# Projecting 11 of 16 chunks inside the attention program, in four units each

## The chip, the cores and the metric

The kernel runs on one core of a Trainium2 chip. The metric is device time in microseconds (us) of one execution, as the median of three executions. Five engines work side by side, each through its own list of instructions in order, and meet at semaphores: TensorE (PE in the profile, its weight loads PEld), VectorE (DVE), ScalarE (ACT), GpSimd (POOL), and SyncE (SP), which issues all DMA transfers here.

## The reference

One transformer layer in fp32: layer norm, attention with 16 heads of 16 columns over 4 sequences of 2048 tokens, a residual, layer norm, a mixture of 8 experts with the two best kept, a residual. What the change touches is the first half:

```python
q = (x @ Wq.T).reshape(b, n, H, HD).transpose(0, 2, 1, 3)
k = (x @ Wk.T).reshape(b, n, H, HD).transpose(0, 2, 1, 3)
v = (x @ Wv.T).reshape(b, n, H, HD).transpose(0, 2, 1, 3)
q = _rope(q)
k = _rope(k)
add_mask = jnp.where(i[:, None] >= i[None, :], 0.0, NEG).astype(x.dtype)
scores = jnp.einsum('bhqd,bhkd->bhqk', q, k) * SCALE + add_mask
attn = jax.nn.softmax(scores, axis=-1)
out = jnp.einsum('bhqk,bhkd->bhqd', attn, v)
...
x = x + _L0_attn_ref(_layernorm(x, axis=-1), ...)
x = x + _L0_ffn_ref(_layernorm(x, axis=-1), ...)
```

## The kernel before

Three programs run one after another, with a barrier between them: `project`, `attend` and `experts` (a fourth, `attend_unbounded`, is skipped on these inputs). The tokens are cut into 16 chunks of 512, four to a sequence.

`project` takes the chunks in turn through a loop. Of one chunk, DVE makes the statistics of the layer norm and ACT the normed rows; PE turns them (8 transposes, L302); ACT and DVE split the result into a high and a low part in a faster fp32 format (`xnT`, L370 and L474); PE forms Q and K (24 products of 512 columns, L326) and V (24 of 256 columns, L336), each as three products of high and low parts. DVE multiplies Q and K in PSUM by the tables of cosine and sine (L484, L485), DVE (for Q) and POOL (for K) put the rotation together, ACT rounds it to a high part (L375), POOL subtracts to get the low one (L425). SP writes V and the parts to memory (`v_dram`, `parts_dram`), as attention wants them in another layout.

`attend` works through 16 groups, each of four heads of one sequence. A group has 40 steps; a step is one block of 128 keys against one chunk of 512 queries, as two pairs of heads. Steps on the diagonal are narrower: 512, 384, 256 or 128 queries. For each step n, PE forms scores 2n and 2n+1 (L750), each a 128x1024 tile for two heads in two of PSUM's eight banks; there are three such slots (banks 0 to 5), taken in turn. ACT takes the exponential of each tile (L791), POOL masks diagonal tiles (L804), PE multiplies by V into banks 6 and 7 (L765). When a chunk of queries is finished, DVE divides by the sums (L814 to L823) and SP stores it. PE's order is written out by hand:

```python
for n in range(len(steps)):
    if n + 1 < len(steps):
        scores(2 * n + 3)
    if n >= 1:
        outputs(n - 1)
    if n + 2 < len(steps):
        scores(2 * n + 4)
```

so scores(m) waits until the exponential of m - 3 has read the same slot. SP loads the heads of group g + 2 when group g has ended: 12 transfers of 256 KB, each to 16 partitions (L156), and one of 1 MB (L150). `experts` then runs chunk by chunk and is not touched.

Of the kernel before, what the change touches and what calls it, by code (L numbers as in the profile page):

```python
# [13 lines left out]
P = 128  # L14
# [11 lines left out]
R = 3  # L26
# [8 lines left out]
LEAD = 2  # L35

# [23 lines left out]
def layer_kernel(nc, x, wqkv, wo, bo, w1, b1, w2, b2, lowest, cent, wr, cos, sin, tri, causal, head_mask, ident, out):  # L60
    ctx = ExitStack()
    with ctx:
        def sb(name, shape, dt=F32):
            return ctx.enter_context(nc.sbuf_tensor(name, shape, dt))

        def sem(name):
            return ctx.enter_context(nc.semaphore(name))


        parts_dram = nc.dram_tensor("parts_dram", (2, 2, B, D, N), F32, kind="Internal").ap()  # L70
        v_dram = nc.dram_tensor("v_dram", (B, P, NG, NKB, JH * 2 * HD), F32, kind="Internal").ap()
# [5 lines left out]
        ident_sb = sb("ident_sb", [P, P])  # L77
        load_const(nc, ctx, sb, sem, ident, ident_sb)
        bounded = sb("bounded", [1, 1], I32)


        parts_stored = [sem(f"a_parts_stored{u}") for u in range(2)]
        v_stored = [sem(f"a_v_stored{u}") for u in range(2)]
        qkv_loaded = [sem(f"b_qkv_loaded{u}") for u in range(2)]
        with ExitStack() as attention:
            def at_top(name, shape, dt=F32):
                return attention.enter_context(nc.sbuf_tensor(name, shape, dt, side="right"))

            groups = [Heads(at_top, qkv_loaded[0], 0)]
            with ExitStack() as s1:  # L90
                project(nc, s1, x, wqkv, cos, sin, head_mask, ident_sb, bank, parts_dram, v_dram, groups[0],
                        parts_stored, v_stored, bounded)
            groups.append(Heads(at_top, qkv_loaded[1], 1))
            weights = ExpertWeights(sb, sem)
            chunks = ChunkInputs(sb, [sem(f"c_att_loaded{u}") for u in range(2)], x, att_dram)
            with ExitStack() as s2:
                attend(nc, s2, tri, bounded, bank, parts_dram, v_dram, att_dram, groups, chunks, parts_stored, v_stored,
                       weights, (wo, bo, w1, b1, w2, b2, lowest, cent, wr))
            with ExitStack() as s3:
                attend_unbounded(nc, s3, causal, bounded, ident_sb, bank, parts_dram, v_dram, att_dram, groups, chunks)  # L100
        with ExitStack() as s4:
            experts(nc, s4, chunks, weights, ident_sb, bank, out)
# [37 lines left out]
def qk_loads(sp, heads, parts_dram, b, g):  # L140
    for to, picked, q in ((heads.q, QPART, 0), (heads.k, KPART, 1)):
        for side in range(SIDES):
            for r, part in enumerate(picked):
                row = side * ROWS + r * HD
                by_head = parts_dram[part, q, bass.ds(b, 1)].rearrange("o (d g j s) t -> s d (o g) j t", g=NG, j=PAIRS, s=SIDES)
                yield to[row:row + HD, :, :].bitcast(F32), by_head[side, :, bass.ds(g, 1)].rearrange("d o j t -> d (o j) t")


def load_v(sp, heads, v_dram, b, g):
    sp.dma_start(heads.v[:].rearrange("p k j r -> p (k j r)"),  # L150
                 v_dram[bass.ds(b, 1), :, g].rearrange("o p k r -> (o p) (k r)")).then_inc(heads.loaded, 16)


def load_heads(sp, heads, parts_dram, v_dram, b, g):
    for to, source in qk_loads(sp, heads, parts_dram, b, g):
        sp.dma_start(to, source).then_inc(heads.loaded, 16)  # L156
    load_v(sp, heads, v_dram, b, g)


def project(nc, ctx, x, wqkv, cos, sin, head_mask, ident_sb, bank, parts_dram, v_dram, heads, parts_stored,  # L160
            v_stored, bounded):

    def sb(name, shape, dt=F32):
        return ctx.enter_context(nc.sbuf_tensor(name, shape, dt))

    def sem(name):
        return ctx.enter_context(nc.semaphore(name))

    NT = 2 * KD
    w_in = sb("a_w_in", [P, KD, 3 * D])
    w = [sb(f"a_w{i}", [P, KD, 3 * D], F32R) for i in range(2)]
    cos_sb = sb("cos_sb", [P, N])
    sin_sb = sb("sin_sb", [P, N])
    x_sb = [sb(f"a_x{u}", [P, TT, D]) for u in range(2)]
    xn = [sb(f"a_xn{u}", [P, TT, D]) for u in range(2)]  # L180
    xnT = [[sb(f"a_xnT{u}{i}", [P, KD, CH], F32R) for i in range(2)] for u in range(2)]
    stats = sb("a_stats", [P, TT, 6])
    mv = sb("a_mv", [P, TT, 2])
    std = sb("a_std", [P, TT, 1])
    rstd = sb("a_rstd", [P, TT, 1])
    shift = sb("a_shift", [P, TT, 1])
    eps = sb("a_eps", [P, 1])
    cosed = [sb(f"a_cosed{q}", [P, KD, CH]) for q in range(2)]
    sined = [sb(f"a_sined{q}", [P, KD, CH]) for q in range(2)]
    rot = [sb(f"a_rot{u}", [P, NT, CH]) for u in range(2)]  # L190
    parts = [sb(f"a_parts{u}", [P, 2, NT, CH], F32R) for u in range(2)]
    v_sb = [sb(f"a_v{u}", [P, TT, H, 2 * HD]) for u in range(2)]

    head_sb = sb("a_head_mask", [P, D])
    gram = sb("a_gram", [P, NT, KD * P])
    row_sums = sb("a_row_sums", [P, NT])
    limits = sb("a_limits", [P, 3])
    largest = sb("a_largest", [1, 3])
    within = sb("a_within", [1, 2])
# [24 lines left out]
    part_high = sem("a_part_high")  # L224
    part_low = sem("a_part_low")


    LN_STEPS = 2
    STORES = 4

    def over_chunks(body, meanwhile=None):


        def run(eng):
            with eng.Fori(0, B - 1) as b:
                for c in range(NC):
                    body(eng, b, c, NC)
            for c in range(NC):
                body(eng, B - 1, c, NC - 1 - c)
                if meanwhile:  # L240
                    meanwhile(eng, c)
        return run

    def halves(b, c):

        return b * (NC // 2) + c // 2 + 1

    with nc.Block() as block:
        @block.sync
        def _(sp):  # L250
            def load_x(n, u):
                sp.dma_start(x_sb[u][:], x[bass.ds(n * CH, CH), :].rearrange("(t p) d -> p t d", p=P))\
                  .then_inc(x_loaded[u], 16)

            load_x(0, 0)
# [3 lines left out]
            load_x(1, 1)  # L259
            sp.dma_start(head_sb[:], head_mask).then_inc(head_loaded, 16)  # L260
            sp.wait_ge(xn_ready, 1 + LEAD)
            load_x(2, 0)

            def preload(sp, c):

                if c == 0:
                    for u in range(2):
                        sp.wait_ge(parts_stored[u], 16 * STORES * (NC // 2 + 1))
                        sp.wait_ge(v_stored[u], 16 * TT * (NC // 2 + 1))
                if c < 3:  # L270
# [1243 lines left out]
```

## Time and profile before

| | us |
|---|---|
| median of three executions (1808.87 to 1812.82) | 1811.46 |
| the profiled execution | 1809.66 |
| its span, from the first to the last instruction | 1807.9 |
| TensorE busy | 1649.2 |
| ScalarE busy | 1398.7 |
| VectorE busy | 963.3 |
| GpSimd busy | 763.5 |

The stages follow each other in the span: projections from 0 to about 232, the hand-over to attention until 262, attention until about 1288, experts until the end. Busy time is the time in which an engine had an instruction under way; the matmuls' ends are modelled, and a busy PE may be waiting between columns. PEclk is the share of TensorE's full clock that was granted.

### The profile page before, as it was taken

The page shows a single profiled execution, that of the slowest core. Times are in us where ns is not written, and L with a number is a line of the kernel's source. Part 1 is how long each engine was busy: PE and PEld are TensorE (multiplying, and loading weights), DVE is VectorE, ACT ScalarE, POOL GpSimd, SP SyncE. Part 2 cuts the span into 40 slices and gives each one's busy share as a digit, 9 for nine tenths or more (in the row PEclk, how much of TensorE's full clock was granted, in tenths as well). Part 3 has the DMA queues.
Part 4 walks back from the last instruction along what each step waited for, and adds up shares of the span by engine and source line. Part 5 has one row for each costly group of instructions (what it writes and reads, how often), then busy time and mean ns, then how long its engine had stood idle before and what let it go on. Part 6 is the DMA issues. An engine that isn't in the chain of part 4 may idle for free. (4 is left out here: it accounts for less than half of the span.)

```text
span 1807.9 us, 33023 instructions
## 1 busy us (share of the span) xinstructions
PE 1649.2 (91%) x11815; PEld 883.8 (49%) x11815; DVE 963.3 (53%) x1737; ACT 1398.7 (77%) x1836; POOL 763.5 (42%) x779
## 2 busy tenths in 40 slices
PE   6787829999999999999999999999579999999998
PEld 5566703333333333333333333333258888888887
DVE  6889905333243333423333243333358888878787
ACT  3444429999999999999999999999545656565553
POOL 2555614333333333333333333433346555555552
PEclk9989959999999999999999999999779999999999
DMA  3888997426525633642762464260011212121201
GB/s 139 288 267 286 263 267 120 57 53 105 74 56 84 102 48 61 103 67 57 138 100 42 70 103 60 52 103 7 11 47 36 70 35 70 35 70 35 70 12 36
DMA packets 105948, 167.15 MB, mean 92 GB/s; under 512 B 10940, under 2 KB 72548, under 8 KB 97380
## 3 DMA queue, kind: packets, MB, share of 16 engines
q1 hardware_dynamic: 105828, 165.57, 42.6%
q8 instruction: 73, 1.20, 0.3%
q14 instruction: 47, 0.39, 0.1%
HBM read 98.41 MB, written 67.11 MB: 92 GB/s over the span
## 5 line engine op out<-in xcount | busy, mean ns | idle before, releaser
L791 ACT ACTIVATE b_probs<-bank 128x1024 f32<-128x1024 f32 (+3 forms) x1280 | 1016.5, 986 | 7.4 <-PE bank L750 1.7
L804 POOL TENSOR_TENSOR b_probs<-b_probs,b_tri 128x256 f32<-128x256 f32 x512 | 371.1, 739 | 649.5 <-ACT b_probs L791 649.4
L765 PE MATMUL bank<-b_probs,b_v 128*32 128x512 f32 (+3 forms) x5120 | 601.8, 542 | 1.6 <-POOL b_probs L804 1.6
L750 PE MATMUL bank<-b_q,b_k 48*128 48x512 f32 (+3 forms) x2560 | 494.8, 444 | 53.2 <-issue 35.2
L750 PEld LDWEIGHTS bank<-b_q,b_k 48*128 48x128 f32 x2560 | 229.4, 184 | 587.2 <-ACT b_probs L791 492.4
L814 DVE COPY b_o<-bank 128x512 f32<-128x512 f32 x64 | 44.2, 691 | 630.1 <-PE bank L765 629.4
L1296 POOL TENSOR_TENSOR c_hid<-c_hid 128x512 fp32r<-128x512 f32 x128 | 165.4, 1294 | 193.6 <-ACT c_hid L1243 193.5
L1438 DVE SCALAR_TENSOR_TENSOR c_acc<-bank,c_gates,c_acc 128x256 f32<-128x256 f32 x448 | 191.8, 473 | 66.2 <-PE bank L1151 66.2
L1240 ACT ACTIVATE c_hid<-bank,c_b 128x512 f32<-128x512 f32 x128 | 88.3, 690 | 166.1 <-PE bank L1140 165.5
L819 DVE RECIPROCAL b_sums<-b_sums 128x512 f32<-128x512 f32 x64 | 214.6, 3353 | 2.2
L1140 PE MATMUL bank<-c_xnT,c_w 128*128 128x512 f32 x768 | 203.5, 402 | 8.0 <-DVE c_xnT L1338 8.0
L1151 PE MATMUL bank<-c_w,c_hid 128*128 128x256 f32 x1536 | 208.3, 285 | 0.0
L1151 PEld LDWEIGHTS bank<-c_w,c_hid 128*128 128x128 f32 x1536 | 194.7, 189 | 10.2 <-issue 3.1
L765 PEld LDWEIGHTS bank<-b_probs,b_v 128*32 128x32 f32 x5120 | 100.8, 108 | 145.0 <-issue 98.1
L1140 PEld LDWEIGHTS bank<-c_xnT,c_w 128*128 128x128 f32 x768 | 137.4, 191 | 35.2 <-issue 7.1
L326 PE MATMUL bank<-a_xnT,a_w 128*128 128x512 f32 x384 | 104.9, 427 | 28.9 <-DVE a_xnT L474 25.0
L425 POOL TENSOR_TENSOR a_parts<-a_rot,a_parts 128x1024 fp32r<-128x1024 f32 x32 | 76.8, 2400 | 84.8 <-ACT a_parts L375 84.8
L326 PEld LDWEIGHTS bank<-a_xnT,a_w 128*128 128x128 f32 x384 | 75.9, 204 | 47.5 <-DVE a_xnT L474 23.2
L375 ACT CAST a_parts<-a_rot 128x1024 fp32r<-128x1024 f32 x32 | 33.6, 1049 | 76.2 <-DVE a_rot L489 35.7
L1243 ACT CAST c_hid<-c_hid 128x512 fp32r<-128x512 f32 x128 | 79.4, 621 | 4.1
L823 DVE TENSOR_TENSOR b_on<-b_o,b_sums 128x512 f32<-128x512 f32 x64 | 60.6, 947 | 2.2
L364 ACT ACTIVATE a_xn<-a_x,a_shift,a_rstd 128x256 f32<-128x256 f32 x64 | 33.2, 589 | 35.7 <-DVE a_shift L468 35.7
(115 smaller groups left out, 1152.0 us busy)
## 6 DMA issues: line engine op xcount, KB each, us to landing
parts_dram<-a_parts SPq DMA_DIRECT2D x64, 512.0 KB, 4.5
b_q<-parts_dram SPq DMA_DIRECT2D x96, 256.0 KB, 9.1
b_k<-parts_dram SPq DMA_DIRECT2D x96, 256.0 KB, 18.4
v_dram<-a_v SPq DMA_DIRECT2D x64, 256.0 KB, 3.0
b_v<-v_dram SPq DMA_DIRECT2D x16, 1024.0 KB, 24.9
a_x<-x SPq DMA_DIRECT2D x16, 512.0 KB, 5.6
att_dram<-b_on SPq DMA_DIRECT2D x256, 32.0 KB, 1.7
c_att_sb<-att_dram SPq DMA_DIRECT2D x16, 512.0 KB, 4.8
```

The lines of the kernel that those rows point to most:

```text
L326: mm = pe.matmul(bank[:, 2 + t, :], w[a][:, k, t * P:(t + 1) * P], xnT[u][z][:, k, :], start=(k + i == 0), stop=(k == KD - 1 and i == 2))
L750: mm = pe.matmul(slot(m)[:, side, off:CH], k_sb[g % 2][of, m % PAIRS, kb * P:(kb + 1) * P], q_sb[g % 2][of, m % PAIRS, c * CH + off:(c + 1 ...
L765: mm = pe.matmul(bank[2 * HD * j:2 * HD * (j + 1), 6 + half[g, c], off:CH], v_sb[g % 2][:, kb, j, :], probs[(2 * n + j // 2) % PB][:, j % ...
L791: nc.scalar.activation(probs[m % PB][:, :, off:CH], slot(m)[:, :, off:CH], ACT.Exp, scale=1.0 / HD).then_inc(probs_ready, 1)
L804: nc.gpsimd.tensor_tensor(probs[m % PB][:, :, off:off + P], probs[m % PB][:, :, off:off + P], tri_sb[:], ALU.mult).then_inc(probs_masked, 1)
L819: nc.vector.reciprocal(sums[:], sums[:]).then_inc(norm_step, 1)
L1140: mm = pe.matmul(bank[:, e % 2, :], w1_sb[a][:, k, e, :], xnT[u][z][:, k, :], start=(k + i == 0), stop=(k == KD - 1 and i == 2))
L1151: mm = pe.matmul(bank[:, Y_BANKS[m % 3], (t % 2) * D:(t % 2 + 1) * D], hid[a][:, e, t * P:(t + 1) * P], w2_sb[z][:, e, :], start=(i == 0), ...
L1240: nc.scalar.activation(hid32[e % HB][:], bank[:, e % 2, :], ACT.Gelu, bias=b1_sb[:, e:e + 1])\
L1243: nc.scalar.copy(hid[0][:, e, :], hid32[e % HB][:]).then_inc(hid_high, 1)
L1296: nc.gpsimd.tensor_tensor(hid[1][:, e, :], hid32[e % HB][:], hid[0][:, e, :].bitcast(F32), ALU.subtract).then_inc(hid_ready, 1)
L1438: ins = nc.vector.scalar_tensor_tensor(out=acc[u][:, t], in0=bank[:, Y_BANKS[m % 3], (t % 2) * D:(t % 2 + 1) * D], scalar=gates[u][:, t, e ...
```

## The change

`project` and `attend` become one program with one list of instructions per engine. Five chunks (`AHEAD`) are projected first, as before, now without a loop. The other 11 (`LATER`) are projected one per group of attention, in four units at fixed steps of the group: the transposes, all of Q, all of K, all of V. A unit takes the next PSUM slot in the same ring of three as the scores do (`ring_order`); scores that come three places after a unit wait until DVE has read it. The work that ACT did for these chunks goes to DVE (normed rows, high part of `xnT`, copying V) and POOL (square root, both rotations, high and low parts). Single buffers serve them, the ones of even chunks.

SP now loads the heads of group 0 in two halves: the first (keys and queries of chunks 0 and 1) before it stores chunk 3, the second once chunk 3 is stored, and only then the input of chunk 5, the first of the later ones. Group 1 is loaded when chunk 4 is stored. The expert weights are loaded in group 11 and prepared by DVE in groups 12 and 13; the expert inputs are loaded near the end of attention. The check that scores are bounded sits inside attention; its branch is needed by SP alone.

The diff, cut:

```diff
+AHEAD = 5
+TURN, QUERIES, KEYS, VALUES = range(4)
+UNIT_AT = {4: TURN, 12: QUERIES, 21: KEYS, 32: VALUES}
+UNITS = len(UNIT_AT)
+LATER = NCH - AHEAD
+def place(n):
+    return (n + TT) // STEPS, (n + TT) % STEPS
+def ring_order(steps):
+    ring = [(True, m) for m in range(3)]
+    for n in range(len(steps)):
+        for m in (2 * n + 3, 2 * n + 4):
+            if m < 2 * len(steps):
+                ring.append((True, m))
+        i, at = place(n)
+        if at in UNIT_AT and i < LATER:
+            ring.append((False, i * UNITS + UNIT_AT[at]))
+    return ring
...
@@ SP
+            for n in range(AHEAD):
+                u = n % 2
+                if n == 3:
+                    all_stored(1)
+                    load_heads(sp, groups[0], parts_dram, v_dram, 0, 0, first_loaded, slice(0, NKB // 2))
+                if n == 4:
+                    all_stored(3)
+                    load_heads(sp, groups[0], parts_dram, v_dram, 0, 0, groups[0].loaded, slice(NKB // 2, NKB))
+                if n + 3 < AHEAD:
+                    sp.wait_ge(xn_ready, done(n + 1))
+                    load_x(n + 3, x_sb[1 - u], x_loaded[1 - u])
+                if n + 1 == AHEAD:
+                    sp.wait_ge(xn_ready, done(n))
+                    load_x(AHEAD, x_sb[0], f_x_loaded)
+                sp.wait_ge(v_ready, done(n))
+                store_v(n, v_sb[u], v_stored[u])
...
@@ PE
+            def slot_free(r):
+                if r >= 3:
+                    of_scores, j = ring[r - 3]
+                    if of_scores:
+                        pe.wait_ge(probs_ready, j + 1)
+                    else:
+                        pe.wait_ge(unit_read, j + 1)
+                elif r >= 1:
+                    pe.wait_ge(qk_read[r - 1], AHEAD + 1)
...
+            def unit(i, kind):
+                j = i * UNITS + kind
+                to = unit_slot(j)
+                slot_free(ring_at[False, j])
+                if kind == TURN:
+                    pe.wait_ge(f_xn_ready, i + 1)
+                    for k in range(KD):
+                        for t in range(TT):
+                            mm = pe.transpose(to[:, k, t * P:(t + 1) * P], xn[0][:, t, k * P:(k + 1) * P], ident_sb[:])
+                elif kind == VALUES:
+                    for t in range(TT):
+                        mm = v_rows(to[:, t // 2, t % 2 * D:(t % 2 + 1) * D], t, 0)
+                else:
+                    pe.wait_ge(unit_read, i * UNITS + TURN + 1)
+                    for t in range(KD):
+                        mm = qk_column(to[:, t, :], KD * (kind - QUERIES) + t, 0)
+                mm.then_inc(unit_summed, 1)
...
+            for n in range(len(steps)):
+                if n + 1 < len(steps):
+                    scores(2 * n + 3)
+                if n >= 1:
+                    outputs(n - 1)
+                if n + 2 < len(steps):
+                    scores(2 * n + 4)
+                i, at = place(n)
+                if at in UNIT_AT and i < LATER:
+                    unit(i, UNIT_AT[at])
...
@@ POOL
+            def rotated(i, q):
+                pool.wait_ge(unit_read, i * UNITS + (QUERIES, KEYS)[q] + 1)
+                nc.gpsimd.tensor_tensor(rot[0][0][:, 0], cosed[0][:, 0], sined[0][:, 1], ALU.subtract)
+                nc.gpsimd.tensor_tensor(rot[0][0][:, 1], cosed[0][:, 1], sined[0][:, 0], ALU.add).then_inc(f_rot_ready, 1)
...
+                nc.gpsimd.tensor_copy(parts[0][q][:, 0], rot[0][0][:]).then_inc(f_part_high, 1)
+                pool.wait_ge(f_part_high, 2 * i + q + 1)
+                nc.gpsimd.tensor_tensor(parts[0][q][:, 1], rot[0][0][:], parts[0][q][:, 0].bitcast(F32),
+                                        ALU.subtract).then_inc(f_part_low, 1)
...
@@ DVE
+            def unit(i, kind):
+                j = i * UNITS + kind
+                of = unit_slot(j)
+                dve.wait_ge(unit_summed, j + 1)
+                if kind == TURN:
+                    nc.vector.tensor_copy(xnT[0][0][:], of).then_inc(f_xnT_high, 1)
+                    dve.wait_ge(f_xnT_high, i + 1)
+                    nc.vector.tensor_tensor(xnT[0][1][:], of, xnT[0][0][:].bitcast(F32), ALU.subtract).then_inc(unit_read, 1)
+                elif kind == VALUES:
...
+                    nc.vector.tensor_copy(v_sb[0][:, :, :, 0:HD], of.rearrange("p a (t h d) -> p (a t) h d", t=2, h=H))\
+                      .then_inc(unit_read, 1)
+                else:
...
+                    dve.wait_ge(f_rot_ready, 2 * i + q)
+                    nc.vector.tensor_tensor(cosed[0][:], of, table(cos_sb), ALU.mult)
+                    nc.vector.tensor_tensor(sined[0][:], of, table(sin_sb), ALU.mult).then_inc(unit_read, 1)
```

With `place`, a group's step 4 is a diagonal of 256 queries of the group before it, 5 a full step, 6 one of 128, 7 full; 12 is a diagonal of 256, 13 full, 14 of 128, 15 and the next four full; 20 to 22 are 512, 512 and 384, 23 full, 24 of 256, 25 full, 26 of 128; 32 is of 256, 33 full, 34 of 128, 35 and those after it full.

## Rows read from the trace of the kernel before

**Rows 1.** Stages: us, busy (x) of PE, PEld, DVE, ACT, POOL; PEclk, DMA share, GB/s.
```profile
0.00:232.00 232.00, 170.47 (x915) 142.57 (x915) 193.85 (x282) 102.42 (x161) 112.42 (x68) 0.95 0.80 247
...
262.00:1288.00 1026.00, 1006.68 (x7672) 329.60 (x7670) 372.72 (x328) 1017.02 (x1281) 371.46 (x513) 1.00 0.47 76
```

**Rows 2.** A full step on PE in order of time: start, us, [idle before <-releaser].
```profile
703.54 0.19 PEld L750 LDWEIGHTS bank<-b_q,b_k 48*128 48x128 f32 x2 [0.84 <-ACT b_probs L791]
703.95 0.19 PEld L750 LDWEIGHTS bank<-b_q,b_k 48*128 48x128 f32 x2 [0.22 <-ACT b_probs L791]
704.38 0.16 PEld L765 LDWEIGHTS bank<-b_probs,b_v 128*32 128x32 f32 x8 [0.25 <-issue]
704.38 1.07 PE L765 MATMUL bank<-b_probs,b_v 128*32 128x512 f32 x8
705.38 0.19 PEld L750 LDWEIGHTS bank<-b_q,b_k 48*128 48x128 f32 x2 [0.84 <-ACT b_probs L791]
```

**Rows 3.** PE, weight loads and ACT around a narrow diagonal step; ACT's last two.
```profile
727.82 0.44 PE L750 MATMUL bank<-b_q,b_k 48*128 48x128 f32 x4
728.20 0.64 PE L765 MATMUL bank<-b_probs,b_v 128*32 128x256 f32 x8
...
728.76 0.19 PEld L750 LDWEIGHTS bank<-b_q,b_k 48*128 48x128 f32 x2 [0.41 <-ACT b_probs L791]
729.00 0.19 PEld L750 LDWEIGHTS bank<-b_q,b_k 48*128 48x128 f32 x2
729.43 0.16 PEld L765 LDWEIGHTS bank<-b_probs,b_v 128*32 128x32 f32 x8 [0.24 <-ACT b_probs L791]
...
729.31 1.02 ACT L791 ACTIVATE b_probs<-bank 128x1024 f32<-128x1024 f32 x1
...
1285.72 0.66 ACT L791 ACTIVATE b_probs<-bank 128x256 f32<-128x256 f32 x2
```

**Rows 4.** PE in order of time over one chunk of the projections.
```profile
184.55 1.09 PE L302 MATMUL bank<-ident_sb,a_xn 128*128 128x128 f32 x8 [1.59 <-ACT a_xn L364]
185.40 3.01 PE L326 MATMUL bank<-a_xnT,a_w 128*128 128x512 f32 x12
188.25 3.03 PE L336 MATMUL bank<-a_w,a_xnT 128*128 128x256 f32 x24
```

**Rows 5.** DVE in order of time: the two products that read Q or K.
```profile
182.31 1.21 DVE L484 TENSOR_TENSOR a_cosed<-bank,cos_sb 128x1024 f32<-128x1024 f32 x1
183.45 1.20 DVE L485 TENSOR_TENSOR a_sined<-bank,sin_sb 128x1024 f32<-128x1024 f32 x1
```

**Rows 6.** A group of instructions, 60 to 230 us: busy, mean ns, idle before.
```profile
L425 POOL TENSOR_TENSOR a_parts<-a_rot,a_parts 128x1024 fp32r<-128x1024 f32 x26 | 62.5, 2405 | 43.7 <-ACT a_parts L375 43.7
```

**Rows 7.** SP's issues; landing of L289 (70:75) and L156 (340:380); page's part 6.
```profile
74.12 0.97 SPq L252 DMA_DIRECT2D a_x<-x  x1
...
343.96 2.75 SPq L156 DMA_DIRECT2D b_q<-parts_dram  x6
346.75 2.75 SPq L156 DMA_DIRECT2D b_k<-parts_dram  x6
...
DMA to landing us min/median/max: 3.5/4.3/6.1
...
DMA to landing us min/median/max: 4.4/13.1/22.0
...
b_v<-v_dram SPq DMA_DIRECT2D x16, 1024.0 KB, 24.9
```

**Rows 8.** In order of time: the sixth exponential (second here); a layer norm.
```profile
266.14 1.98 ACT L791 ACTIVATE b_probs<-bank 128x1024 f32<-128x1024 f32 x2
...
1314.26 1.40 DVE L1351 BATCH_NORM_STATS2 c_stats<-c_x 128x6 f32<-128x256 f32 x4
...
1316.54 1.03 POOL L1280 TENSOR_TENSOR c_rstd<-c_var_eps,c_minus_half 128x4 f32<-128x4 f32 x1 [4.43 <-DVE c_var_eps L1361]
...
1317.61 0.73 DVE L1367 TENSOR_SCALAR c_xn<-c_x,c_mv,c_rstd 128x256 f32<-128x256 f32 x2 [1.15 <-POOL c_rstd L1280]
```

More of the change, by code:

```diff
@@ new lines, in layer_kernel @@
+        first = (nc.sbuf_base + 31) // 32 * 32
+        last = nc.sbuf_usable_end // 32 * 32
+        sb("kept", [P, (KEPT + 64) // 4])
+        kept = Area(nc, first, first + KEPT)
+        ident_sb = kept("ident_sb", [P, P])
+        load_const(nc, ctx, sb, sem, ident, ident_sb)
+        bounded = kept("bounded", [1, 1], I32)
+        projection = kept.offset
+        weights = ExpertWeights(kept, sem)
+        weights.inputs(kept)
+        chunks = ChunkInputs(Area(nc, weights.inputs_at, first + KEPT), [sem(f"c_att_loaded{u}") for u in range(2)], x,
+                             att_dram)
@@ L171, in sem, with attend @@
+def attend(nc, ctx, kept, area, x, wqkv, cos, sin, head_mask, tri, ident_sb, bank, bounded, parts_dram, v_dram, att_dram,
+           chunks, weights, weight_sources):
     def sem(name):
@@ L185, in project @@
[L185 to L195, printed above, removed]
@@ L228, in project @@
     LN_STEPS = 2
     STORES = 4
[L231 to L246, printed above, removed]
+    steps = step_order()
+    first_of, last_of = {}, {}
@@ L295, in _ @@
+            sp.wait_ge(gram_step, 8)
+            with where(sp, bounded, 1):
+                sp.wait_ge(weights.low_ready, 1)
+                for k in range(2):
+                    sp.wait_ge(o_stored[k], 16 * JH * (NC * NG // 2))
+                for n in range(2):
+                    chunks.load(sp, n, n)
+            store_chunk(len(finished) - 1)
+            for k in range(2):
+                sp.wait_ge(o_stored[k], 16 * JH * len(finished) // 2)
         @block.tensor
@@ L348, in _ @@
+            outputs(len(steps) - 1)
         @block.scalar
@@ new lines, in _ @@
+            root(0)
+            pool.wait_ge(tri_loaded, 16)
+            for n in range(len(steps)):
+                _, c, kb = steps[n]
+                if on_diagonal[n]:
+                    off = first_column(c, kb)
+                    for m in (2 * n, 2 * n + 1):
+                        pool.wait_ge(probs_ready, m + 1)
+                        nc.gpsimd.tensor_tensor(probs[m % PB][:, :, off:off + P], probs[m % PB][:, :, off:off + P],
+                                                tri_sb[:], ALU.mult).then_inc(probs_masked, 1)
+                i, at = place(n)
+                if at == 15 and i < LATER:
+                    rotated(i, 0)
+                if at == 35 and i + 1 < LATER:
+                    root(i + 1)
+                if at == 36 and i < LATER:
+                    rotated(i, 1)
+                if at == 19 and i == LATER + 1:
+                    weights.root(nc, pool)
@@ new lines, in _ @@
+            later_statistics(0)
+            later_normed(0)
+            for n in range(len(steps)):
+                if n - 1 in finished_at:
+                    normalise(finished_at[n - 1])
+                i, at = place(n)
+                if at in UNIT_AT and i < LATER:
+                    unit(i, UNIT_AT[at])
+                if i == 0 and at == 6:
+                    bound()
+                if at == 33 and i + 1 < LATER:
+                    later_statistics(i + 1)
+                if at == 39 and i + 1 < LATER:
+                    later_normed(i + 1)
+                if at == 20 and i == LATER + 1:
+                    weights.highs(nc, dve)
+                if at == 20 and i == LATER + 2:
+                    weights.lows(nc, dve)
@@ L653, in sb, with attend_unbounded @@
+            normalise(len(finished) - 1)
+    return groups
+def attend_unbounded(nc, ctx, causal, bounded, ident_sb, bank, parts_dram, v_dram, att_dram, heads, chunks):
     def sb(name, shape, dt=F32):
```

846 lines of the change are left out of this document (455 added, 391 removed).

## The prediction

> **What bounds the kernel now.** I read the stages first, then the weight loads of PE in order of time, then the few places where ACT runs dry. In the projections no engine is full: PE is busy 170 of 232 us, DVE 194, and the DMA engines work at a share of 0.80 [rows 1]. In attention ACT is busy 1017 of 1026 us [rows 1]: one exponential ends behind the other, and a full step of two takes 705.38 - 703.54 = 1.84 us, 0.92 each [rows 2]. That is the bound, and the change adds nothing to ACT there. The question is how far PE is from being a second bound. PE's busy time of 1007 us can't tell. The order of its weight loads can: from the start of a step's outputs to the next scores it takes 704.38 to 705.38 = 1.00 us (the 0.84 that the row puts down to ACT is the time in which the outputs' products stream, 1.07 with their modelled end), and two scores back to back take 728.76 to 729.43 = 0.67 [rows 2, 3]. So PE needs 1.67 of the 1.84 us, and the 0.2 us that it waits for ACT in front of the second scores [rows 2] is all that it has. A unit of 3 us can't be slipped into that.
>
> **What is removed.** Chunks 5 to 15, the barrier and the load of the first heads leave the front. Today the sixth exponential starts at about 267.05 (266.14 and one exponential later) [rows 8]. I take the sixth because in the new order PE issues scores 0 to 4 and then the first TURN unit, which needs chunk 5 loaded and normed; everything behind it waits. So the term is the time of that unit.
>
> SP's own queue sets it. Up to chunk 2's last store nothing changes: SP is done at 74.1, where today it issues an input, and the store lands 6.1 us behind its issue, at about 79 [rows 7]. Behind that the transfers stand in line. A whole load of heads is issued at 344.0 and its last part lands 24.9 us behind an issue at 349.5, at 374.4, so 30.4 us, of which 2.3 are latency (the first lands 4.4 us after its issue, the twelve then every (349.1 + 22.0 - 348.4) / 11 = 2.06) [rows 7]: 28 us of the queue, 14 for a half. Chunk 3's stores are 3 MB; in the projections the share of 0.80 moved 247 GB/s [rows 1], which is 3.2 us per MB of a full queue, so 10 us. Hence: 79 + 14 + 10 = 103, chunk 3 is stored; SP waits for that, issues the second half (2.3 us of latency), 14 more: 119.5; chunk 5's input comes behind it, 0.5 MB, 1.6 us: 121. Then DVE's statistics up to the root 1316.54 - 1314.26 = 2.3, POOL's root 1.0, norming 4 x 0.36 = 1.4 [rows 8], and hops of semaphores, 0.3: 126. The unit itself 0.85 [rows 4], to the next exponential 0.55 [rows 3], up to 1 us more at a half clock after the pause: **128.5**. Removed: 267.05 - 128.5 = **138.5 us**. The first five exponentials run earlier and cost nothing. A 4 KB piece of a half load may cost as much as an 8 KB piece does now, which no row shows: from 14 us up to 28 for each half, so this term lies between 110 and 146 (the latter if chunk 3's stores overlap the loads); I take the value by bytes, as the stores' pieces are small too and move at twice the rate.
>
> **What is added beside attention.** By rows 4 a chunk's units hold PE for 0.85 (TURN), 2.85 (Q), 2.85 (K) and 2.9 (V, 24 products; its 3.03 has a tail): 9.45 us, 104 for eleven chunks. What ACT loses is not that sum. It has at most two tiles in hand when a unit starts, and then the ring bites: scores three places behind the unit wait for DVE's reading, and all outputs stand behind them on PE. I follow Q at step 12. Let 0 be the end of the first exponential of step 13. The unit starts at 0.2 (slot free, PE through with the scores before), PE is free at 3.1. ACT has had a full tile (to 0.92) and one of 128 queries (0.28, the second of the last row of rows 3) and is dry at 1.2. Scores to the end of a full exponential on a dry ACT take 728.76 to 729.31 + 1.02, 1.57 us, and 0.8 less for 128 queries [rows 3]: the next ends at 3.85 in place of 1.47, **2.4 lost**. Outputs of 256 queries (scores 0.19, then 0.56 [rows 3]) hold PE until 3.87; the next scores end in an exponential at 5.44, 0.5 later than ACT would manage (which has 0.2 of idle there today): **0.5**. The scores behind them have the unit's slot three places back: unit's end 3.2, DVE's two products 182.31 to 184.65 = 2.34 [rows 5], two hops 0.15: 5.7, exponential's end 7.27 in place of 6.36: **0.9**. The outputs follow only then (0.43 + 1.00 [rows 2]) and delay one more tile: **0.5**. Then PE is ahead again. Q: 4.3 us.
>
> The same walk at the other places: K at 21 (tiles in hand of 384 and 512 queries, neighbours of 256) 2.0 + 0.3 + 0.8 + 0.7 = 3.8; V at 32, as Q, but DVE reads once, 1.2 as one product of rows 5, and nothing waits for it: 2.4 + 0.5 + 0.2 = 3.1; TURN at 4, 0.85 on PE, but DVE's copy and subtraction read the same size, 1.2 each by rows 5, with a wait between: 0.4 + 0.5 + 0.9 + 0.5 = 2.3. A group loses **13.5 us**, eleven 148.5; 0.9 of the first TURN is in the term above: **147.6 us**. Below, the price is bounded by PE's room: 28 full steps x 0.17 = 4.8 us of a group's 1026 / 16 = 64 [rows 1 to 3] taken off 9.45: 4.7 a group, 51 us. Above, by nothing that I can name but POOL, next.
>
> **Edits that I cost at nothing, and their cover.** POOL: rotations, copy and subtraction; the subtraction is 2.4 us, the rotations half the size twice, 2.4; no row has POOL's copy of such a tile, between 0 and the 2.4 of an operation with two inputs [rows 6]. So up to 7.2 us, from Q's reading at 5.7 to 13, and the next masks are due at step 20, later than 16; behind K's, at 36, there are four full steps and half a step 35, 8 us. If that fails, outputs wait for masks and a unit costs up to 1.5 more, 16 us in all. DVE: attention uses it 373 of 1026 us [rows 1], the units add some 12 us a group, and `normalise` (steps 7, 15, 27, 35) lies away from the units' reads. SP: a group's load takes 30 of 64 us and the new stores 10, and the next group's load is issued at step 11, 30 steps ahead of need; its waits for parts fall where POOL is long done. Group 1's load, behind chunk 4's stores, ends near 165, wanted at about 195. The expert inputs are issued some 9 us before attention ends, 2 MB, and would cost 5 us if late. The weights move to a DVE that has room. The check on `bounded` costs PE three transposes.
>
> **The sum.** 1809.66 - 138.5 + 147.6 = 1818.8 us against the profiled execution, which is 1.8 below the median: 1820 for a median.
>
> **The rivals.** (1) *ACT loses only what PE is held.* If PE's queue hides part of the hand-over between units and scores, or the room that PE has (0.17 a full step) is in hand before each unit, DVE's reading no longer ends last and a group loses about 9.5: 1809.7 - 138.5 + 104 = 1775 (median 1777), faster. For it: PE's room is real, and my walk charges four small losses to each unit. Against it: the room is capped by the ring, as scores can't run more than three tiles ahead. It decides at a group's loss of 12.6 us. (2) *The front ends later.* Half loads that cost by piece, or an SP held at a full queue, put chunk 5's input 20 to 28 us later: 1842. Against: nothing but that the stores move small pieces well. (3) *PE has room.* Weight loads fill 330 of attention's 1026 us, 32% [rows 1]; if PE's free time were of that order the units would vanish beside ACT: 1809.7 - 138.5 = 1671, or 1723 with the lower bound above.
>
> The Trainium skill (Perfetto Trace Analysis, Identifying the Most-Contended Engine) says to judge TensorE's headroom by the share of its weight loads, and not by matmul busy time. By that rule the third rival would be the likely one; the 1.00 us from outputs to scores without a wait speaks against it here.
>
> **How the numbers follow.** My forecast 0.55, between 1800 and 1835; (1) 0.25; (2) 0.13; (3) 0.07. The range leaves out (3) and the tails: 1768 to 1848. A measurement can tell 0.2% of this kernel from no change, so same means 1808 to 1815: 0.12 of the forecast's chance, 0.02 of it below. Faster: 0.25 + 0.07 + 0.02 = 0.34; slower: 0.41 + 0.13 = 0.54. The likeliest case's own range is 1800 to 1835.
>
> **What would show it.** In the new profile: the first TURN at 126 to 128 with PE idle before it on DVE and the input's landing; groups with units about 77.5 us apart (loads of heads), groups 11 to 15 at 64; ACT idle about 150 us between there, with PE's scores as the releaser; DVE's second product of Q and K followed at once by scores; the experts' stage unchanged. I am wrong if groups with units come in under 74, or if the first TURN is not near 127.

## The result, and the profile of the changed kernel

| | before | changed |
|---|---|---|
| median, us (range, runs) | 1810.16 (1807.51 to 1812.82, 4) | 1828.01 (1827.55 to 1830.06, 4) |
| profiled execution, its span | 1809.66, 1807.9 | 1827.71, 1825.6 |
| sixth exponential starts | 267.05 | 123.37 |
| last exponential ends | 1286.38 | 1303.28 |
| from there to the end of the span | 521.5 | 522.3 |

The changed kernel takes 1.0103 times as long as before (95% interval 1.0091 to 1.0115): slower by 1%, where 1820 was predicted. The front is 143.7 us shorter, attention from the sixth exponential on is 160.6 us longer (1303.28 - 123.37 against 1286.38 - 267.05), the experts are as they were: -143.7 + 160.6 + 0.8 = +17.7, the difference of the two spans.

Stages of the changed kernel, as [rows 1]: the pause and attention. The columns are those of that group.
```profile
93.00:123.00 30.00, 3.93 (x14) 2.43 (x14) 3.69 (x14) 4.75 (x6) 1.02 (x1) 0.50 0.99 259
123.00:1304.00 1181.00, 1132.10 (x8269) 419.10 (x8271) 513.15 (x540) 1026.25 (x1275) 515.01 (x611) 0.99 0.51 99
```
ACT is no longer full: 1026 of 1181 us, where it was 1017 of 1026. PE is busy 1132 of 1181. In the pause the DMA engines run at a share of 0.99 and hardly anything else does: this is a wait for transfers.

The front in order of time (start, us, [idle before <-releaser]), SP's issues first, then DVE, PE and ACT; it answers to [rows 7, 8].
```profile
99.16 2.67 SPq L163 DMA_DIRECT2D b_q<-parts_dram  x6
105.40 0.43 SPq L465 DMA_DIRECT2D a_x<-x  x1
...
115.98 1.41 DVE L960 BATCH_NORM_STATS2 f_stats<-a_x 128x6 f32<-128x256 f32 x4 [33.20 <-DMA a_x<-x]
...
90.90 1.65 PE L654 MATMUL bank<-b_q,b_k 48*128 48x512 f32 x6 [10.80 <-DMA b_v<-v_dram]
120.67 1.94 PE L688 MATMUL bank<-ident_sb,a_xn 128*128 128x128 f32 x8 [24.81 <-DVE a_xn L977]
...
123.37 1.02 ACT L786 ACTIVATE b_probs<-bank 128x1024 f32<-128x1024 f32 x1 [25.61 <-PE bank L654]
```
The first half of the heads has landed at 90.90, SP's wait for chunk 3's stores ends at 99.16, the second half and chunk 5's input are there at 115.98, and TURN follows at 120.67. The sum had 93, 103, 121 and 126 for these four: each of the three transfers up to the landing was 1 to 2 us faster than taken. From the input's landing to the exponential it takes 7.4 us (7.5 in the sum). SP's queue sets the front, as predicted; the size was 5 us off.

Groups of attention, from the first exponential of their step 0 to that of the next group: group 3 with units, group 14 without, and group 14 of the kernel before. The last line is from the waits over the whole span of the changed kernel (us, times, longest).
```profile
348.29:426.38 78.09, 74.23 (x540) 28.89 (x536) 36.13 (x41) 64.79 (x81) 36.06 (x41) 1.00 0.54 109
1170.46:1234.30 63.84, 62.75 (x484) 20.59 (x480) 22.94 (x20) 63.52 (x82) 23.02 (x32) 1.00 0.48 75
...
1153.49:1217.36 63.87, 62.75 (x484) 20.59 (x480) 22.92 (x20) 63.52 (x82) 23.10 (x32) 1.00 0.47 75
...
ACT b_probs L786 <- PE bank L654: 175.8, 157, 25.6
```
78.09 against 63.84 us: 14.25 us for the four units of a chunk, and ACT's busy time is the same within 1.3 us. Groups 1 to 10 take 78.1 each (79.3 in groups 2, 5 and 8); before, every group took 63.87.

The unit of Q in group 1: selected lines of PE, DVE and ACT in order of time, to be read beside [rows 3 to 5].
```profile
215.12 3.02 PE L590 MATMUL bank<-a_xnT,a_w 128*128 128x512 f32 x12
218.17 1.22 DVE L1005 TENSOR_TENSOR a_cosed<-bank,cos_sb 128x1024 f32<-128x1024 f32 x1 [5.76 <-PE bank L590]
218.44 0.38 ACT L786 ACTIVATE b_probs<-bank 128x256 f32<-128x256 f32 x1 [2.45 <-PE bank L654]
219.31 1.21 DVE L1006 TENSOR_TENSOR a_sined<-bank,sin_sb 128x1024 f32<-128x1024 f32 x1
219.44 1.02 ACT L786 ACTIVATE b_probs<-bank 128x1024 f32<-128x1024 f32 x1 [0.62 <-PE bank L654]
220.58 0.50 PE L654 MATMUL bank<-b_q,b_k 48*128 48x512 f32 x2 [1.18 <-DVE a_sined L1006]
221.13 1.02 ACT L786 ACTIVATE b_probs<-bank 128x1024 f32<-128x1024 f32 x1 [0.67 <-PE bank L654]
222.55 1.94 ACT L786 ACTIVATE b_probs<-bank 128x1024 f32<-128x1024 f32 x2 [0.40 <-PE bank L654]
```
The unit starts at 215.12 and holds PE until 218.06, when the weights of the next scores are loaded. ACT is dry for 2.45 us, until 218.44. DVE reads the unit to 220.5 (218.17 to 219.31, then 1.21 more); the scores three places behind the unit wait for it (1.18 on `a_sined`) and start at 220.58; ACT idles 0.62, 0.67 and 0.40 once more. The walk in the prediction had 2.4, 0.5, 0.9 and 0.5.

### The profile page after: what moved, and what is told of

It is laid out like the page before. It is cut to its first block and busy times, and to the rows that moved or that the text cites. A ratio compares the mean times of both kernels' runs of the same rounds, so it can differ in the third digit from the quotient of the medians.

```text
span 1825.6 us, 32549 instructions
## 1 busy us (share of the span) xinstructions
PE 1666.1 (91%) x11815; PEld 881.0 (48%) x11815; DVE 975.9 (53%) x1770; ACT 1343.4 (74%) x1725; POOL 829.0 (45%) x835
## 5 line engine op out<-in xcount | busy, mean ns | idle before, releaser
L786 ACT ACTIVATE b_probs<-bank 128x1024 f32<-128x1024 f32 (+3 forms) x1280 | 1030.9, 963 | 179.3 <-PE bank L654 175.8
L654 PE MATMUL bank<-b_q,b_k 48*128 48x512 f32 (+3 forms) x2560 | 514.8, 448 | 58.8 <-DVE a_sined L1006 20.9
L1005 DVE TENSOR_TENSOR a_cosed<-bank,cos_sb 128x1024 f32<-128x1024 f32 x22 | 26.9, 1225 | 165.0 <-PE bank L590 165.0
L590 PE MATMUL bank<-a_xnT,a_w 128*128 128x512 f32 x384 | 97.5, 404 | 7.4 <-DVE a_xnT L891 3.8
L590 PEld LDWEIGHTS bank<-a_xnT,a_w 128*128 128x128 f32 x384 | 70.5, 190 | 25.3 <-DVE a_xnT L891 4.2
L1022 DVE TENSOR_TENSOR b_on<-b_o,b_sums 128x512 f32<-128x512 f32 x64 | 72.3, 1129 | 4.8 <-DMA att_dram<-b_on 2.7
L987 DVE CAST a_xnT<-bank 128x1024 fp32r<-128x1024 f32 x11 | 13.5, 1224 | 85.8 <-PE bank L688 85.8
L1326 PE MATMUL bank<-c_wo,c_att 128*128 128x256 f32 x384 | 53.2, 289 | 2.9 <-POOL c_att L1504 2.9
```

Source lines behind the costliest of these rows:

```text
L590: mm = pe.matmul(to, w[a][:, k, t * P:(t + 1) * P], xnT[u][z][:, k, :], start=(k + i == 0), stop=(k == KD - 1 and i == 2))
L654: mm = pe.matmul(scores_slot(m)[:, side, off:CH], k_sb[g % 2][of, m % PAIRS, kb * P:(kb + 1) * P], q_sb[g % 2][of, m % PAIRS, c * CH + off ...
L786: nc.scalar.activation(probs[m % PB][:, :, off:CH], scores_slot(m)[:, :, off:CH], ACT.Exp, scale=1.0 / HD).then_inc(probs_ready, 1)
```

## The experiments

Each was run beside the kernel before on one chip; the ratios are to it. The changed kernel was not run again beside them: the kernel before had 1809.2 to 1809.7 us in these runs and 1810.2 in the first, so a difference to the changed kernel is good to about 2 us. Two theories stood against each other at first: the walk of the prediction (PE's holding, then DVE's reading in front of the scores three places behind, then the outputs behind these), and the first rival, that ACT loses only what PE is held.

**Reading the unit once.**
```
-  nc.vector.tensor_tensor(cosed[0][:], of, table(cos_sb), ALU.mult)
-  nc.vector.tensor_tensor(sined[0][:], of, table(sin_sb), ALU.mult).then_inc(unit_read, 1)
+  nc.vector.tensor_tensor(cosed[0][:], of, table(cos_sb), ALU.mult).then_inc(unit_read, 1)
```


> The units of Q and K leave out DVE's product with the sines (the rotation then takes old sines); PE's products and everything else stay. Theory (scores three places behind a unit wait for DVE's reading, and all outputs behind them): Q and K lose 0.9 less each in the second place and up to 0.5 less behind it, 2.3 to 2.9 us a group, 25 to 32 in all, and with the waits of PE the half clock behind them in groups 2, 5 and 8 goes too (3.5 us): 1793 to 1800 us. Rival (ACT loses only what PE is held by the products): nothing changes, 1828 us.

Measured: 1809.39 us, ratio 1.0001 (0.9989 to 1.0012), 18.6 under the changed kernel. Group 3:
```profile
341.99:418.02 76.03, 74.00 (x540) 28.81 (x536) 33.88 (x39) 64.57 (x81) 35.98 (x41) 1.00 0.56 112
264.84:341.99 77.15, 75.23 (x540) 29.09 (x536) 33.56 (x39) 64.58 (x82) 35.99 (x41) 0.98 0.55 110
```
A group loses 2.1 us less (76.03), though PE is held as long as ever: behind Q in group 1 ACT's first two waits are as they were (2.46 and 0.62 us), and those of 0.67 and 0.40 are gone. That speaks against the first rival, which had 0, and for the walk, which had 2.3 to 2.9. The whole is 9 us over the expectation, mostly for another reason, in the second row: group 2 takes 77.15 at a mean granted clock of 0.98. Five groups of this kernel lose 1.1 to 2.2 us in this way, 7.9 in all, and not none as I had expected; three do in the changed kernel (last section).

**One product in place of three.**
```
-  mm = qk_column(to[:, t, :], KD * (kind - QUERIES) + t, 0)
+  mm = qk_column(to[:, t, :], KD * (kind - QUERIES) + t, 0, PRODUCTS[:1])
```
and the same for V.

> The units of Q, K and V leave out two of their three products (high by high only), so each holds PE about 1.0 us in place of 2.9; DVE reads as much as before. Theory: the first stretch in which ACT is dry falls from 2.2 to 2.7 us to about 0.6, what lies behind it (reading, outputs) stays: 3 x 1.9 = 5.7 us a group less, 63 in all, 1765 us. Rival (DVE's reading ends last, PE's products are hidden beside it): under 1 us a group, 1817 to 1828 us.

Measured: 1773.18 us, ratio 0.9800 (0.9784 to 0.9817), 54.8 under the changed kernel.
```profile
332.95:405.49 72.54, 68.68 (x508) 23.92 (x504) 36.15 (x41) 64.81 (x82) 36.09 (x41) 1.00 0.58 117
258.36:332.95 74.59, 70.83 (x508) 24.36 (x504) 36.16 (x41) 64.90 (x82) 36.08 (x41) 0.95 0.57 113
...
211.49 0.38 ACT L786 ACTIVATE b_probs<-bank 128x256 f32<-128x256 f32 x1 [0.60 <-PE bank L654]
```
Group 3 takes 72.54, 5.55 less; 5.7 was expected. So each us by which PE is held less comes back in full, and reading alone doesn't set the loss. The last row is ACT behind Q in group 1: its first wait falls from 2.45 to 0.60 us, and the three later ones stay (0.62, 0.67, 0.40). Most of the 8 us over the expectation is the clock again: groups 2, 4, 5, 8 and 9 are 1.1 to 2.3 us longer, 9.7 in all, as group 2 at 0.95. Both parts of the walk are there, and each stays when the other shrinks.

**The same units in other places.** Issued between the scores and the outputs of the steps with 128 queries:
```
-UNIT_AT = {4: TURN, 12: QUERIES, 21: KEYS, 32: VALUES}
+UNIT_AT = {6: TURN, 14: QUERIES, 26: KEYS, 34: VALUES}
...
                     scores(2 * n + 3)
+                if at in UNIT_AT and i < LATER:
+                    unit(i, UNIT_AT[at])
                 if n >= 1:
                     outputs(n - 1)
                 if n + 2 < len(steps):
                     scores(2 * n + 4)
-                if at in UNIT_AT and i < LATER:
-                    unit(i, UNIT_AT[at])
```


> The same four units, each issued between the scores and the outputs of the four steps of 128 queries (6, 14, 26, 34), behind which two or more full steps follow. Theory: ACT has two full tiles in hand or nearly so, and DVE's reading is over before a scores needs the unit's place: TURN loses about 0.9, Q, K and V about 2.9 each, 9.7 a group in place of 14.2, and PE has no wait long enough to lose its clock: 1828 - 11 x 4.5 - 3.5 = 1775 us. Rival (ACT loses what PE is held, wherever the unit stands): 1828 us.

Measured: 1768.65 us, ratio 0.9772 (0.9755 to 0.9788), 59.4 under the changed kernel. Group 3, and the unit of Q in group 1:
```profile
331.41:404.59 73.18, 71.56 (x540) 28.32 (x536) 35.09 (x41) 63.94 (x81) 35.95 (x41) 1.00 0.59 116
...
208.93 3.03 PE L591 MATMUL bank<-a_xnT,a_w 128*128 128x512 f32 x12
212.88 0.73 PE L655 MATMUL bank<-b_q,b_k 48*128 48x512 f32 x4
213.14 1.22 DVE L1007 TENSOR_TENSOR a_sined<-bank,sin_sb 128x1024 f32<-128x1024 f32 x1
213.43 1.02 ACT L787 ACTIVATE b_probs<-bank 128x1024 f32<-128x1024 f32 x1 [2.68 <-PE bank L655]
```
The same products hold PE for the same 2.95 us (208.93 to 211.88), but ACT idles once, 2.68 us, and not four times: when it comes to the place behind the unit, DVE has read it. A group takes 73.18, 9.3 over one without units, which is what PE is held (9.45). The first rival's price was right, then, for units in these places, and wrong for those of the change. Its sum is 1775 for the profiled execution, and this one took 1769.08: up to the start of group 1 it is 9 us shorter than in that sum (185.1 against 323.2 - 138.5 + 9.45 = 194.2), and the weights take 3.6 back in groups 12 and 13 (below).

**Chunk 5's input earlier.** `load_x(AHEAD, ...)` with its wait is moved from behind the second half of the heads to the front of `if n == 4: all_stored(3)`.

> SP issues chunk 5's input ahead of its wait for chunk 3's stores and of the second half of the heads. Theory: the first TURN no longer waits for it; the exponentials up to step 4 (five more) run beside the loads, and the second half of the heads, 1.6 us later for the input ahead of it, is what ends last: the exponential of step 5 comes 10 to 12 us earlier, 1817 us (1812 to 1822). Rival (the transfers' queue is the bound whatever stands first in it): 1825 to 1830 us.

Measured: 1814.65 us, ratio 1.0033 (1.0021 to 1.0046), 13.4 under the changed kernel.
```profile
92.75 0.88 SPq L465 DMA_DIRECT2D a_x<-x  x1
...
101.24 1.41 DVE L960 BATCH_NORM_STATS2 f_stats<-a_x 128x6 f32<-128x256 f32 x4 [18.20 <-DMA a_x<-x]
...
108.64 1.02 ACT L786 ACTIVATE b_probs<-bank 128x1024 f32<-128x1024 f32 x1 [10.88 <-PE bank L654]
115.92 4.26 ACT L786 ACTIVATE b_probs<-bank 128x1024 f32<-128x1024 f32 x5 [1.27 <-PE bank L654]
...
115.38 0.73 PE L654 MATMUL bank<-b_q,b_k 48*128 48x512 f32 x4 [1.05 <-DMA b_v<-v_dram]
```
The input lands at 101.24, 14.7 us earlier, and the sixth exponential moves by as much, to 108.64. At 115.38 the scores of chunk 2 wait 1.05 us for the second half of the heads. So 1 us of the 14.7 is given back, and the order in SP's queue was worth the rest.

**The experts' weights elsewhere.** In the changed kernel groups 12 and 13 take 64.5 and 66.8 us, though they have no units. DVE, POOL, PE and a stretch of 2 us with its granted clock (0.50) in group 13, POOL in group 12, and two groups of POOL's instructions in attention of the kernel before (busy, mean ns):
```profile
1134.94 2.28 DVE L230 TENSOR_TENSOR c_w<-c_w_in,c_w 128x2048 fp32r<-128x2048 f32 x1
1137.14 2.82 DVE L231 TENSOR_TENSOR c_w<-c_w_in,c_w 128x2048 fp32r<-128x2048 f32 x1
...
1136.81 5.34 POOL L850 TENSOR_TENSOR b_probs<-b_probs,b_tri 128x256 f32<-128x256 f32 x4 [9.11 <-ACT b_probs L786]
...
1140.60 1.07 PE L674 MATMUL bank<-b_probs,b_v 128*32 128x512 f32 x8 [1.53 <-POOL b_probs L850]
...
1142.33 1.93 PE L674 MATMUL bank<-b_probs,b_v 128*32 128x512 f32 x8
...
1143.00:1145.00 2.00, 2.00 (x16) 0.59 (x12) 0.00 (x0) 1.26 (x3) 0.00 (x0) 0.50 1.07 127
...
1070.82 3.08 POOL L247 TENSOR_TENSOR c_cent_s<-c_cent_n,c_cent_half 8x1 f32<-8x1 f32 x1 [7.59 <-DVE c_cent_n L220]
...
L804 POOL TENSOR_TENSOR b_probs<-b_probs,b_tri 128x256 f32<-128x256 f32 x512 | 371.1, 739 | 649.5 <-ACT b_probs L791 649.4
L616 POOL TENSOR_TENSOR c_cent_s<-c_cent_n,c_cent_half 8x1 f32<-8x1 f32 x1 | 0.6, 552 | 7.2 <-DVE c_cent_n L591 7.2
```
Four masks take 5.34 us, 1.34 in the mean in place of 0.74 before, while DVE subtracts weights, and the outputs wait 1.53 us for them. The mean hides that one mask of the four takes most: one by one they take 1.00, 2.77, 0.91 and 0.77 us, and that of 2.77 (1137.78 to 1140.55) runs beside the whole rest of the subtraction of 2.82. Behind the wait the granted clock falls to its lower level, as in the last section, and the next outputs but one take 1.93 us: of the 2.9 us that group 13 loses, 1.5 are this, for in the kernel that reads once the same wait (1.52) is followed by no fall, and the group takes 65.3. POOL's root of eight numbers takes 3.08 us beside DVE's casts, in place of 0.55 before. The edit splits DVE's work into pieces (`wo` and `w1` in one, `w2` and `b2` in the next) at steps 18 and 38, and moves the root behind the masks of step 34:
```
...
-  if at == 20 and i == LATER + 1: weights.highs(nc, dve)
-  if at == 20 and i == LATER + 2: weights.lows(nc, dve)
+  if at == 18 and i == LATER + 1: weights.highs(nc, dve)
+  if at == 38 and i == LATER + 1: weights.more_highs(nc, dve)
+  if at == 18 and i == LATER + 2: weights.lows(nc, dve)
+  if at == 38 and i == LATER + 2: weights.more_lows(nc, dve)
+  if at == 18 and i == LATER + 3: weights.centers(nc, dve)
```


> The experts' weights are prepared by DVE in pieces at steps 18 and 38 of groups 12 to 14, where POOL has no masks, and POOL's root stands behind the masks of step 34. Theory (masks and the root on POOL are drawn out beside DVE's operations on these weights, and outputs wait for them): 0.6 us in group 12 and 2.9 in group 13 come back, 1824.5 us. Rival (the loss at steps 23 to 25 of these groups has another cause): 1828 us.

Measured: 1824.70 us, ratio 1.0082 (1.0068 to 1.0095). The first two masks of the same steps:
```profile
1137.12 1.68 POOL L855 TENSOR_TENSOR b_probs<-b_probs,b_tri 128x256 f32<-128x256 f32 x2 [9.12 <-ACT b_probs L791]
```
The first is still drawn out (0.99 us, and 0.72 for the second), but no output waits for them, and the root takes 0.55. Groups 12 and 13 take 63.84 each, as those beside them, and 3.3 us come back.

**Half units.** Q, K and V in two halves each, with seven units a chunk; the part of `normalise` behind its copy is put off to steps 8, 17, 28 and 36:
```
+UNIT_AT = {(6, BETWEEN): (TURN, 0), (7, AT_END): (QUERIES, 0), (15, AHEAD_OF_SCORES): (QUERIES, 1),
+           (18, AHEAD_OF_SCORES): (VALUES, 0), (27, AHEAD_OF_SCORES): (KEYS, 0),
+           (35, AHEAD_OF_SCORES): (KEYS, 1), (38, AHEAD_OF_SCORES): (VALUES, 1)}
+REST_AT = (8, 17, 28, 36)
...
-  for t in range(KD):
-      mm = qk_column(to[:, t, :], KD * (kind - QUERIES) + t, 0)
+  mm = qk_column(to[:, 0, :], KD * (kind - QUERIES) + part, 0)
...
+  if left and (at in REST_AT or i >= LATER):
+      divided(left.pop(0))
```


> Q, K and V in halves of 1.43 us of PE, so seven units a chunk: TURN at step 6 between scores and outputs, Q at 7 and 15, V at 18 and 38, K at 27 and 35; what follows normalise's copy is put off by one or two steps (8, 17, 28, 36) so that it doesn't stand ahead of a reading on DVE. Theory: ACT has two full tiles in hand, 1.84 us, so a half unit costs it about 0.7 to 1.2 in place of 2.9 for a whole one in the best place: TURN 0.9 + 2 x 0.8 (between outputs and scores: K) + 4 x 1.2 + 0.75 of every group = 8.0 to 8.5 us a group, 1.5 to 2 under the kernel with whole units between scores and outputs: 1747 to 1752 us. Rival (PE's own time is the bound, 9.45 a group less the little that it has to spare, and the cut only adds hand-overs): 1768 us or more.

Measured: 1750.73 us, ratio 0.9675 (0.9660 to 0.9690), 18 under the kernel with whole units in the better places. Lengths and places changed together here; what each is worth alone no run shows.

**Half units, input early, weights in pieces.**

> The kernel with half units, and with chunk 5's input issued early (13 us when alone) and the weights in pieces (3.5 us expected). Theory (the three lie in different stretches and add): 1749 - 13 - 3.5 = 1733 us. Rival (with the first TURN at step 6 the input's arrival was hidden anyway, and the second half of the heads ends last in both): 1746 us.

Measured: 1737.96 us, ratio 0.9604 (0.9590 to 0.9619): 12.8 less, where 16.5 would be the sum. Group 3:
```profile
317.08:388.53 71.45, 69.69 (x538) 26.98 (x536) 37.86 (x46) 64.84 (x80) 36.10 (x42) 1.00 0.59 119
...
116.01 0.49 PE L671 MATMUL bank<-b_q,b_k 48*128 48x512 f32 x2 [3.76 <-DMA b_v<-v_dram]
```
A group takes 71.45, 7.6 over one without units, and PE is busy in 69.69 of it. The second row is in front: there PE waits 3.76 us for the second half of the heads, so a part of the gain from the early input is hidden, as the rival said, though not all of it: group 1 starts 9.6 us earlier than with half units alone (174.1 against 183.7), where the early input had brought 13.6 to the changed kernel. The weights, too, had less to give: groups 12 and 13 lost 2.1 us with half units, and 3.6 in the changed kernel.

**What a late reading costs.** The kernel with half units, but all of `normalise` at once at steps 7, 15, 27 and 35 again (`if left:` in place of the condition above).

> The kernel with half units, in which DVE does all of normalise at once again at steps 7, 15, 27 and 35 (6 us each), ahead of the readings of the half units at 7, 15, 27 and 35. Theory (scores three places behind a unit wait for DVE's reading, and DVE works in order): the readings come 4 to 5 us late, 3.5 to 4.3 us lost four times in a group, 16 to 17 in all, 180 to 190 us: 1930 to 1940 us, and more where PE loses its clock in these waits. Rival (only PE's holding costs, DVE has room): 1751 us.

Measured: 1993.32 us, ratio 1.1017 (1.0972 to 1.1061). DVE and PE behind the half unit of Q at step 7:
```profile
215.66 3.35 DVE L1034 RECIPROCAL b_sums<-b_sums 128x512 f32<-128x512 f32 x1
219.66 0.69 DVE L1018 TENSOR_TENSOR a_cosed<-bank,cos_sb 128x512 f32<-128x512 f32 x1
220.26 0.68 DVE L1019 TENSOR_TENSOR a_sined<-bank,sin_sb 128x512 f32<-128x512 f32 x1
...
221.00 0.44 PE L666 MATMUL bank<-b_q,b_k 48*128 48x384 f32 x2 [2.73 <-DVE a_sined L1019]
223.66 1.93 PE L686 MATMUL bank<-b_probs,b_v 128*32 128x512 f32 x8
```
DVE comes to the unit without a pause at 219.66, behind the reciprocal of 3.35 us and the rest of `normalise`; the scores wait 2.73 us for its reading, and the outputs at 223.66 then take 1.93 us, those of a half clock. 180 to 190 us were expected for this, and it is 243, half clock included; how much of it is the clock stays open. No product was added: it is the order on DVE, and what its waits bring with them.

**The second half of the heads in two quarters**, on top of the fastest kernel so far:
```
-  load_heads(sp, groups[0], parts_dram, v_dram, 0, 0, groups[0].loaded, slice(NKB // 2, NKB))
+  for loaded, c in ((second_loaded, 2), (groups[0].loaded, 3)):
+      load_heads(sp, groups[0], parts_dram, v_dram, 0, 0, loaded, slice(c * TT, (c + 1) * TT))
```


> The fastest of the kernels so far (half units, input early, weights in pieces); in front the second half of the first heads is loaded in two quarters with a semaphore each, so that chunk 2's comes first. Theory (a piece costs by its bytes): the quarter lands 6 to 7 us earlier, ACT's wait of 6.8 us at step 9 of group 0 goes: 1731 us. Rival (these pieces of 2 KB cost as much as those of 4 KB): no change, 1738 us, or up to 7 us more if the last quarter is late at step 20.

Measured: 1731.67 us, ratio 0.9569 (0.9553 to 0.9585). The eleventh exponential, chunk 2's first, starts at 113.16 with 0.34 us of idle before it:
```profile
113.16 1.03 ACT L810 ACTIVATE b_probs<-bank 128x1024 f32<-128x1024 f32 x1 [0.34 <-PE bank L675]
```
The last transfer of the first quarter is issued at 106.65 and lands 3.1 to 3.7 us later, some 6 us ahead of the 116.0 at which the half was there. So pieces of 2 KB cost by their bytes here; this is the fastest kernel of the case, 4.3% under the kernel before.

**Seven chunks ahead in place of five** (`AHEAD = 7`, otherwise as changed).

> Seven chunks projected ahead and nine beside attention, in whole units as in the changed kernel. Theory (the change trades a chunk in front for 14.2 us of lost time of ACT; the transfers' queue, full up to the sixth exponential, takes about 13 us more for each chunk): 1828 + 2 x 13.2 - 2 x 14.2 - 1 or 2 us of half clock = 1824 us. Rival (the pause of 25.6 us of ACT in front is filled by the two chunks): 1800 us.

Measured: 1819.01 us, ratio 1.0054 (1.0039 to 1.0069).
```profile
141.13 1.02 ACT L786 ACTIVATE b_probs<-bank 128x1024 f32<-128x1024 f32 x1 [5.24 <-PE bank L654]
```
The sixth exponential comes at 141.13, 17.8 us later for two chunks, and group 1 starts 19.7 us later (210.58 against 190.93): 9 to 10 each and not 13.2, as ACT's pause is 5.24 us in place of 25.61. The balance of the change is seen in this: with whole units in their places a chunk costs 14.2 beside attention and, for these two, 9 to 10 ahead of it.

## Why the prediction was near, point by point

- **The bound.** ACT was the bound, and PE the second one: right. The room that the order of the weight loads gave (0.17 a full step) was the one to reckon with. The rule of the Trainium skill (Perfetto Trace Analysis, Identifying the Most-Contended Engine), by which the share of weight loads tells TensorE's headroom (beside the share of peak arithmetic, which no view here gives), does not hold in attention: in the changed kernel's group 3 the share is 37% (28.89 of 78.09 us), and yet each us that PE's products took away or gave back in these places was ACT's.
- **The front.** 143.7 us in place of 138.5, from three transfers that were each 1 to 2 us faster than the bytes by the rows of before. The mechanism was as told, the half clock after the pause too: the first TURN takes 1.94 us, where the sum had 0.85 and up to 1 more.
- **The units.** By ACT's ends less the durations of its exponentials, TURN costs 2.6, Q 4.4, K 3.9, V 3.35, 14.2 a group (2.3, 4.3, 3.8, 3.1 and 13.5 in the sum). All four places of the walk are in the rows of Q, and taking away a reading or two products takes away its own part. Over groups 0 to 10 this gives 153.6 us (142.2 in groups 1 to 10, and 11.4 in group 0, whose TURN lies in front) in place of 147.6.
- **The first rival** (1775) was wrong for the change, but its size is right where the unit stands well: the walk's small losses belong to the places, not to the units. I had seen that the place decides (K at 21, with other tiles in hand, had another price), and not asked which place would be the best.
- **Edits costed at nothing.** SP's queue, group 1's load, the experts' input and POOL's rotations were hidden as told. The weights on DVE were not: 0.6 and 2.9 us in groups 12 and 13, of which some 2 are the waits for POOL and 1.5 the clock behind one of them. The step that failed is "the weights move to a DVE that has room": it looked at DVE's queue, and not at POOL beside it. The Trainium skill (SBUF — State Buffer, Who interferes with whom) says that a DVE instruction with two inputs in SBUF holds up a GpSimd one that reads SBUF, and that casts can too. The mask of 2.77 us and the root of 3.08 agree with it, and moving DVE's work away brought the time back.
- **What was not in the sum.** 3.5 us of half clock in groups 2, 5 and 8, and the 1.5 in group 13.
- **The signs.** The first TURN starts at 120.67, where 126 to 128 was named and one not near 127 was to count against the prediction: this sign was missed, by the 5 us of the front. Groups with units are 78.1 us apart (77.5), groups 11, 14 and 15 take 63.8 and 12 and 13 64.5 and 66.8 (64 for all five); ACT's idle time with PE as the releaser is 175.8 us in all, 150 without the pause of 25.6 (150); behind DVE's second product the scores follow at once, and the experts' stage is the same.

Together: -5.2 for the front, +6.0 for the units, +3.4 for the weights, +3.5 for the clock, +0.8 behind attention and +0.4 outside the span make 8.9, the distance from the sum (1818.8) to the profiled execution (1827.71). That the first two cancel but for 0.8 us is luck: they have nothing to do with each other.

## What to carry to other kernels

Work that is slipped into the queue of an engine beside a saturated one costs three times over: the time that it holds the queue, the reading of its result if that guards a place in a ring, and what stands in order behind the two. So choose its place by what the saturated engine has in hand there, cut it to that length, and see that the engine that reads it has nothing long queued ahead. Before moving a small job to an engine with room, look at which other engine works at its memory in the same us.

## What the hardware showed that was not expected

Behind some of PE's waits of 1.2 us for `a_sined` the granted clock falls to the lower level. Stretches of 1 us in group 2 (PE to POOL, then PEclk, DMA share, GB/s), and the outputs in them:
```profile
298.00:299.00 1.00, 0.33 (x2) 0.19 (x2) 0.62 (x1) 0.55 (x1) 0.30 (x1) 1.00 1.14 131
299.00:300.00 1.00, 1.00 (x10) 0.20 (x8) 0.00 (x0) 0.76 (x1) 1.00 (x2) 0.51 0.94 123
...
301.00:302.00 1.00, 1.00 (x8) 0.49 (x4) 0.00 (x0) 0.17 (x1) 0.94 (x2) 0.50 1.01 131
302.00:303.00 1.00, 1.00 (x14) 0.48 (x12) 0.24 (x1) 1.00 (x2) 0.92 (x2) 0.78 1.13 131
...
299.13 1.93 PE L674 MATMUL bank<-b_probs,b_v 128*32 128x512 f32 x8
```
The level is 1.2 in place of 2.4 GHz for about 3.4 us; a full step's outputs take 1.93 in place of 1.06 us, and ACT loses 1.16 to 1.2 us more. The same wait in groups 1, 3 and 4 is followed by no fall, and in the kernel that reads once the falls stand behind TURN in place of Q. Nor does a group or a unit keep its fall. The kernel with the weights elsewhere and the one with the early input have the instructions of the changed kernel in groups 1 to 10; in the first the falls are in groups 5 and 9, both behind TURN, in the second in 5, behind Q, and in 8, behind TURN. What picks the groups is open; none of the runs was made for it. In the kernels with units in the better places no group with units is longer than its neighbours by more than 0.2 us, and their traces have no fall in groups 1 to 10.
